# Strip 0's row sums kept in pads of its own tiles, and a warming up of TensorE that is three matmuls shorter

## The edit

Strip 0's first and second sums are written into the two pad columns beside the strip, N and N+1, and its third into the pad column of the transposed strip. The last piece is read one column wider (332 instead of 331), so that it takes all three along. The instruction that added the three sums, and the wait for it, are gone, as is the tile `sums`. The first memset clears both pad columns of `AT` instead of one. The second part of the warming up has 11 matmuls instead of 14.

```diff
-    WARM, WARM2 = 8, 14
+    WARM, WARM2 = 8, 11
...
-        sums = sb("sums", [P, 3])
...
-            nc.vector.memset(AT[:, :, N:N + 1], 0.0).then_inc(zeroed, 1)
+            nc.vector.memset(AT[:, :, N:NP], 0.0).then_inc(zeroed, 1)
...
                 for c, (c0, c1) in enumerate(chunks(d)):
-                    if c1 < N:
-                        total = sums[:, c:c + 1] if d == 0 else ring_strip(d, p, N, N + 1)
+                    if d == 0 and c == 2:
+                        dve.wait_ge(zeroed, 1)
+                        total = AT[:, 0, N:N + 1]
+                    elif c1 < N:
+                        total = ring_strip(d, p, N + c, N + c + 1)
                     else:
                         total = deg[:p, k:k + 1]
-                        c1 = N + 1
+                        c1 = N + 2 if d == 0 else N + 1
                         dve.wait_ge(s_done, s_count(d) - 1)
-                        if d == 0:
-
-                            nc.vector.tensor_scalar(ring_strip(0, P, N, N + 1), sums[:, 0:1], sums[:, 1:2],
-                                                    sums[:, 2:3], ALU.add, ALU.add).then_inc(pad_done, 1)
-                            dve.wait_ge(pad_done, 1)
-                            dve.wait_ge(zeroed, 1)
```

More of the change, by code:

```diff
@@ L175, in gcn_residual_layernorm_kernel @@
         s_done = sem("s_done")
-        pad_done = sem("pad_done")
         mask_done = sem("mask_done")
```

## The program it belongs to

```python
def reference(x, adj):                       # x 1354 x 512, adj 1354 x 1354, both float32
    a = (adj + adj.T) * 0.5
    a = a + eye(1354)
    deg = sum(a, axis=1)
    dinv = where(deg > 0, deg ** (-0.5), 0.0)
    norm = dinv[:, None] * a * dinv[None, :]
    y = (adj @ norm) @ x                     # adj stands in for the coefficient matrix
    return layernorm(x + y, axis=-1)         # eps 1e-5
```

## The kernel as it stood

| what | value |
|---|---|
| time, median of 3 (lowest to highest) | 173.09 us (173.02 to 173.56) |
| profiled execution: its own time, and its span | 172.96 us, 171.2 us |
| TensorE matmul busy | 165.1 us, 96% of the span |
| VectorE busy | 106.2 us, 62% |
| ScalarE busy | 53.2 us, 31% |
| DMA share between 1/8 and 1/3 of the span | 0.9 or more in nearly every slice, 405 to 413 GB/s |
| granted clock of TensorE over the span | 0.998 |
| strip 0's first weight load on TensorE starts | 8.99 us |

### Its profile

The page is one execution under the profiler, slowest core; times in us unless marked ns, Lnnn a source line. Parts: engine busy times, 40 slices in busy tenths (PEclk is TensorE's granted clock), DMA queues, the critical chain, the costliest instruction groups (busy, mean ns, idle before and its releaser), DMA issues.

```text
span 171.2 us, 2314 instructions
## 1 busy us (share of the span) xinstructions
PE 165.1 (96%) x849; PEld 145.0 (85%) x849; DVE 106.2 (62%) x208; ACT 53.2 (31%) x76; POOL 23.5 (14%) x42
## 2 busy tenths in 40 slices
PE   6999999999999999999999999999999999999990
PEld 6988888888888888999988888889999988888880
DVE  6798996978998239285146178455312347677542
ACT  2144444434442339282137221111132311110002
POOL 2213431432441000000000011010000001211101
PEclk9999999999999999999999999999999999999999
DMA  5999999999982900003002004311210001441111
GB/s 158 400 413 412 406 407 411 409 244 289 413 235 60 298 0 0 4 13 84 0 0 59 16 0 123 123 61 65 68 56 0 0 4 61 123 123 61 61 65 63
DMA packets 9276, 24.77 MB, mean 145 GB/s; under 512 B 1302, under 2 KB 1814, under 8 KB 9264
## 3 DMA queue, kind: packets, MB, share of 16 engines
q1 hardware_dynamic: 8832, 24.03, 41.1%
q10 hardware_dynamic: 432, 0.58, 1.0%
HBM read 20.32 MB, written 2.88 MB: 136 GB/s over the span
## 4 chain that ended last, share of the span: by engine, by line
PE 96%; DVE 1%; POOL 0%; issue 0%; ACT 0%; POOLq 0%; ACTq 0%
PE bank L766 12%; PE bank L768 12%; PE bank L767 12%; PE bank L829 10%; PE bank L838 10%; PE bank L833 10%; PE bank L779 7%; PE bank L777 7%; PE bank L778 7%; PE bank L763 4%; PE bank L773 2%; PE bank L772 2%; PE bank L789 2%; PE bank L784 1%; PE bank L783 1%
## 5 line engine op out<-in xcount | busy, mean ns | idle before, releaser
L483 ACT ACTIVATE w_hi<-AT 128x640 fp32r<-128x640 f32 (+1 forms) x21 | 15.5, 742 | 42.8 <-PE bank L768 30.9
L766 PE MATMUL bank<-u_hi,w_hi 128*128 128x512 f32 (+1 forms) x65 | 25.3, 389 | 0.0
L768 PE MATMUL bank<-u_hi,w_lo 128*128 128x512 f32 (+1 forms) x65 | 25.1, 386 | 0.0
L767 PE MATMUL bank<-u_lo,w_hi 128*128 128x512 f32 (+1 forms) x65 | 25.1, 386 | 0.0
L637 DVE TENSOR_TENSOR w_lo<-AT,w_hi 128x640 fp32r<-128x640 f32 (+1 forms) x21 | 17.2, 823 | 10.2 <-ACT w_hi L483 10.1
L396 POOL TENSOR_TENSOR rstd<-mv,mhalf 128x1 f32<-128x1 f32 x11 | 6.0, 550 | 109.6 <-DVE mv L657 109.6
L829 PE MATMUL bank<-v_hi,w_hi 128*128 128x512 f32 x72 | 17.9, 391 | 0.0
L838 PE MATMUL bank<-v_hi,w_lo 128*128 128x512 f32 x72 | 17.8, 389 | 0.0
L833 PE MATMUL bank<-v_lo,w_hi 128*128 128x512 f32 x72 | 17.8, 389 | 0.0
L833 PEld LDWEIGHTS bank<-v_lo,w_hi 128*128 128x128 f32 x72 | 13.5, 188 | 2.8
L838 PEld LDWEIGHTS bank<-v_hi,w_lo 128*128 128x128 f32 x72 | 13.5, 188 | 2.9
(11 more groups left out here) (94 smaller groups left out, 292.3 us busy)
## 6 DMA issues: line engine op xcount, KB each, us to landing
AT<-in_adjt SPq DMA_DIRECT2D x9, 677.0 KB, 16.8
xs<-in_x SPq DMA_DIRECT2D x21, 256.0 KB, 4.4
ring_early<-in_adj SPq DMA_DIRECT2D x7, 677.0 KB, 17.2
out<-xs SPq DMA_DIRECT2D x11, 256.0 KB, 2.0
ring_own<-in_adj SPq DMA_DIRECT2D x2, 677.0 KB, 11.3
ring_own<-in_adj SPq DMA_DIRECT2D x2, 256.0 KB, 3.9
t_hi<-t_hi SPq DMA_DIRECT2D x2, 253.9 KB
ring_own<-in_adj SPq DMA_DIRECT2D x1, 338.5 KB
```

The source lines that it names most:

```text
L483: nc.scalar.activation(at_part(w_hi, n), at_source(n), ACT.Copy).then_inc(h_hi_done, 1)
L766: nc.tensor.matmul(dst, hi, v_high, start=first, stop=False)
L767: nc.tensor.matmul(dst, hi, v_low, start=False, stop=False)
L768: return nc.tensor.matmul(dst, lo, v_high, start=False, stop=last)
```

## Expected

TensorE, 96% busy with matmuls, was taken to bound the kernel; 0.45 us won at strip 0 and 0.4 us lost at strip 1's low part summed to -0.05 us, 173.05 us; predicted 173.0 us, range 172.55 to 173.35.

## Measured

The edit hardly moved the run time (+0.35%).

| | before | after |
|---|---|---|
| time, median of 13 (lowest to highest) | 173.02 us (172.88 to 173.56) | 173.86 us (173.24 to 174.06) |
| profiled execution: time, span | 172.96, 171.2 us | 173.84, 171.9 us |
| TensorE matmul busy | 165.1 us | 164.7 us |
| granted clock over the span | 0.998 | 0.994 |

The ratio is 1.0035, with a 95% interval of 1.0027 to 1.0044: slower by 0.5 to 0.8 us. The time lies above the range that was given.

The account below looks back on a forecast made before the run.

Parts of the forecast that it names:

- -0.45 + 0.4 = -0.05 us: Whole kernel: strip 0's matmuls start 0.4 to 0.5 us earlier, TensorE then waits 0.4 us at strip 1's low part; 173.05 us.
- The carrying over: TensorE's matmul chain, from 1.7 us almost to the end: an earlier strip 0 start shortens the kernel one to one, without new gaps.
- The removed sum instruction was to bring dinv 0.3 us earlier: Start of strip 0: without the 0.27 us instruction, dinv and first scaled piece come about 0.3 us earlier, piece ready near 8.5.
- The warming up was to end before the data: TensorE before strip 0: three fewer matmuls save 0.81 us, ending near 8.2 instead of 8.99, then a pause of about 0.3 us.
- The gain was to be given back at strip 1's low part: TensorE near 18 us: the low part stays at 18.03 us, so TensorE waits there for the 0.4 us won.
- The fall of the clock behind a pause: Ahead of strip 0: 0.3 us pause halves one eight-matmul group's rate, giving 174.8 us; slower by over 0.3% had chance 0.07.

## Review

### Why the prediction was wrong, and where it was right

**The main cause.** The forecast was 173.0 us, no change beyond 0.3%. The kernel became slower (173.86 against 173.02 us, ratio 1.0035) because VectorE's instruction stream became two instructions shorter, and an 8 KB instruction fetch that used to end before the last store is issued (168.0 us) now comes while that store moves (169.8 us). One of the 16 DMA engines ends its share 0.5 us behind the others, and the store lands 2.6 instead of 2.0 us after its issue. Experiments show it. Two idle instructions put back late on VectorE took the fetch back to 168.0 us and the time to 173.20 us (before, on that chip: 173.13). Two redundant waits taken from the kernel before, with nothing of the change in it, moved the fetch to 169.2 us and the time up to 173.55 us. The change of the sums alone, with the long warming up, took 173.72 us; the short warming up alone 173.03 us. Taking six redundant waits out of the changed kernel moved the fetch to 2 us behind the end of the kernel's span and gave 173.28 us (before, on that chip: 173.13), so it isn't the number of instructions but the place of the fetch. Why the engine falls behind by 0.5 us when the fetch took it for 0.3 us in one trace and for 0.55 in two others, no run shows.

The trace does not name the engine that a fetch is for. That it is VectorE's follows from what moved it: edits of VectorE's stream alone. It also fits the counts. A fetch of queue 14 at 81.1 us before and 83.1 after comes in all eight traces when 191 VectorE records have begun, and the last one, in the seven that have it, when 319 or 320 have, so about 128 instructions lie between two fetches of 8 KB. (Queue 14 has others in between, at 125.0 us before and 124.9 after; they did not move with VectorE's stream and are taken to be another engine's.) The Trainium skill, in "Vector Engine (DVE) Microarchitecture Reference", section 1.2, "Instruction fetch and dispatch (NX sequencer)", gives an instruction 64 bytes, and 128 of them are 8 KB; by that the trace agrees. The Trainium skill, in "Runtime: NRT & Kernel Launch", section "Instruction fetch mechanics", has the sequencer fetch ahead in blocks of 16 KiB and calls the cost mostly hidden. The 8 KB fetches of queue 14 here differ from that size, and this one was not hidden: it cost 0.5 us.

**The sum left out the last store: the step that failed.** The prediction took TensorE's matmuls as the chain almost to the end and carried their start over one to one. Its sum, -0.45 + 0.4 = -0.05 us, had terms from the first 18 us alone; the landing of the last store had none, so its change stood at nothing without a reason. That term measures +0.5 to +0.6 us. The carrying over was right up to the store's issue: 150.6 to 150.7 us pass in all eight traces between strip 1's low part and that issue. The trace of the kernel before could have raised the question: one of its earlier stores, with an instruction fetch beside it, landed after 2.6 us instead of 2.0.

**The removed sum instruction was to bring dinv 0.3 us earlier: wrong.** The prediction subtracted the 0.27 us of the instruction from the start of the next. But that next one also waits for strip 0's last transposed columns, and without the instruction the trace shows the wait bare: 0.36 us, start at 7.10 us against 7.09, so here the removal brought nothing. In the three other traces without the instruction the columns came a little sooner (waits of 0.18 and 0.29 us in two) and this sum started at 6.87, 6.91 and 7.03 us: up to 0.2 us was won there, and never 0.3.

**The warming up was to end before the data: right, with a smaller gain.** TensorE was through with it at 8.40 us (forecast: near 8.2), then waited 0.56 us for the first scaled piece, and began its weight loads at 8.93 instead of 8.99 us, a gain of 0.06 us and not 0.45, since the piece came no sooner.

**The gain was to be given back at strip 1's low part: right as a mechanism.** VectorE makes that part behind strip 2's sums, which wait for strip 2's transpose (0.28 us in the changed kernel), and TensorE waits for it. It was released at 18.23 us, 0.15 later than before, because the transpose landed later in that execution (the sum began at 14.99 us against 14.85). In the experiments with the same order this start lay between 14.77 and 14.90 us with the long or the short warming up, and without a link to the change. With the low part put ahead of strip 2's sums the wait was gone and the last store was issued 0.23 us sooner, though the time did not show it.

**The fall of the clock behind a pause: did not happen.** After a pause of 0.96 us, in the kernel with the short warming up alone, the groups of eight matmuls started at 10.73, 12.55 and 14.36 us, the pace of before (1.81 us each), and the granted clock reads 1.00, the upper of its levels, from 8 to 168 us. Its mean over the span was 0.993, against 0.998 before; the difference lies behind TensorE's last matmul (0.60 and 0.79 from 168 to 172 us).

**What stays open.** The median spans of the kernels whose traced fetch falls on the store are 171.75 to 171.9 us, those of the others 171.1 to 171.3: this 0.5 us is explained. The medians of the time differ by 0.84 us between after and before, the ratio stands for 0.6. The part of the time outside the span was 1.96 us in the median after and 1.81 for the kernel before in the executions beside the experiments; it varied among the experiments too (1.79 to 2.14 us; the 2.14 is that of the kernel with six waits fewer, whose trace has two instruction fetches behind the span), and no run shows what sets it.

### What to carry to other kernels

Look at what follows the last compute instruction, too: the landing of the last store is on the path whatever bounds the kernel, and one instruction fetch on one DMA engine can delay it by half a microsecond. When a small edit moves the time by a few tenths of a per cent and the engines' rows do not explain it, list the instruction fetches of both traces against the last transfers, look in the trace of before for a transfer that once landed late beside a fetch, and test with two idle instructions more. Before subtracting an instruction from a chain, ask whether the next one had another wait that ended at the same moment.

### What the hardware showed that was not expected

- A fetch of 8 KB beside a store of 256 KB, spread over 16 engines: the engine with the fetch went on alone for 0.5 us at 23 GB/s, while the store's bulk took 0.8 us. Without it the whole store landed 2.0 us after its issue, with it 2.5 to 2.6 us. A fetch of 16 KB beside an earlier store made that one land after 2.6 us in the kernel before.
- The warming matmuls of 14 calls took 3.49, 3.77 and 4.40 us in three executions; in the last, TensorE began the real work at 9.64 us. At full pace 22 of their instructions took 2.62 us (0.119 us each), while 16 in the first part took 3.78 us (0.236 us each). The rate doubles at one moment, which differs from execution to execution: their starts lie 0.21 us apart up to 6.5 us in the kernel before, 6.1 us in the one after, 5.0 with the short warming up alone and 7.8 with the sums alone, and 0.11 us apart from there on. The views print a granted clock of 1.00 on both sides of it, but the traces hold no clock record before that moment: the first record begins there, so the 1.00 ahead of it is not a reading. With 11 calls a late execution has less to hold back; the spans with the short warming up alone lay between 171.1 and 171.4 us, those of before beside it between 171.0 and 171.8 us.
